# Moving work across the joint of an attention stage and a gated feed-forward stage

## The chip, the cores and the metric

One NeuronCore of a Trainium2 chip runs the whole program. The metric is the device time of one execution in microseconds (us); a profiled execution also has a trace, whose own clock starts with the first instruction. The engines work side by side and wait for one another by semaphores: TensorE (PE, with its weight loads as PEld), VectorE (DVE), ScalarE (ACT), GpSimd (POOL) and SyncE (SP, which here issues all DMAs). Each engine takes its own instructions strictly in the order in which they are written.

## The reference, cut to what matters

Four layers follow one another on 4 x 1024 tokens of 128 features; each is `x = layernorm(x + layer(x))`. The first is attention with 16 heads of 64, the second a gated feed-forward with two inner layers of 512 x 512, the third a state-space mixer, the fourth a ternary feed-forward. The change touches the end of the first layer and the beginning of the second:

```
out = softmax(q k^T / 8, masked) v        # per batch and head
x = layernorm(x + out @ Wo)
h = silu(x W1 * s1) * (x W2 * s2)         # gates
h = gelu(h H1 * t1); h = gelu(h H2 * t2)  # two inner layers
x = layernorm(x + (h W3) * s3)
```

## The kernel before, in words

Attention goes over 32 pairs (batch, two heads). A pair has two halves of its queries, c = 0 and c = 1. A step `score c j` of a pair makes the scores of 128 keys on TensorE, their exponentials on ScalarE (L433, four slots of SBUF) and the addition of the exponentials of two key blocks on GpSimd (`add`, L364): the running sum from which the softmax denominator comes. `pv c j` weighs the values, `drain` takes the result out of PSUM, `sum` makes the denominator on TensorE (L583) and its logarithm and exponential on ScalarE, `invert` the refined reciprocal on VectorE (L671, L675), `scale` the scaled output on GpSimd (L372). SP then writes it to the DRAM tensor `attended`, one `send` for each half of a pair. In `add`, c = 1 takes only the columns behind the mask: additions (1,4) to (1,7) are 1024, 768, 512 and 256 columns wide.

The order of all this is a written list: `MID` for most pairs, `LAST` for pair 31, `END` for what is left over. Every engine walks through the same list and does its own part of each step; a step that is not an engine's own is passed over. `-1` in a step means the second half of the pair before.

Into `LAST` three steps of the next stage are woven, one part for each engine. `project` multiplies the first chunk of 512 tokens with Wo on TensorE (64 matmuls of 128 columns, L936), rounds the five weight matrices on ScalarE (L879), makes the lower parts of three of them on VectorE (`weights_lo`, L1032: what the rounding lost), and adds the residual and takes mean and variance on VectorE (`norm1`, to L1048). `normed` takes the root of the variance on GpSimd (`power`, L823) and then normalises the tokens on VectorE in four pieces (L1053); on VectorE it also makes the lower parts of the last two weight matrices, f_hl (2048 columns) and f_w3l (512). `turned` transposes the normed tokens on TensorE (L944), rounds them on ScalarE (L884), makes their lower part on VectorE (`tokens_lo`, L1081) and copies the normed tokens on GpSimd (`keep`, L840).

The gated stage goes over eight chunks of 512 tokens. For each, TensorE makes eight units of gates (`gated`), four units of the first and four of the second inner layer (L952 to L954, 12 matmuls of 512 columns in a unit), and the output layer (L1006 to L1008). Between them ScalarE applies the function, GpSimd makes the upper half of the result (L833) and VectorE the lower (L1086). The projection and normalisation of chunk i + 1 are woven into chunk i: its `project` stands behind the last unit of the first inner layer. The buffer of the attended rows `f_ot` (2 MB) is single; SP loads chunk i + 1 into it when the projection of chunk i is done (`wo_done`), and the residual rows `f_xt` when their addition is done. The load of chunk 1 is the first instruction of `Gated.sync`, behind all sends of attention.

Of the kernel before, what the change touches and what calls it, by code (L numbers as in the profile page):

```python
# [12 lines left out]
ALU = mybir.AluOpType  # L13
# [7 lines left out]
BANK = 512  # L21
# [42 lines left out]
def attention_and_gated(nc, xT, wpk, ident, masks, pick, ot_d, following, x_tok, scales, s3, y_d):  # L64
# [11 lines left out]
    ITERS = BATCH * PAIRS  # L76
# [5 lines left out]
    ESLOTS = 4  # L82
# [22 lines left out]
    def ahead(kind, *at):  # L105
# [6 lines left out]
        score 0 0, max 1 6, max 1 7, score 0 1, pv -1 6, fold, pv -1 7, drain -1, score 0 2, pv 0 0, turn 1  # L112
        score 0 3, score 1 0, sum -1, pv 0 1, pv 0 2, pv 0 3, invert -1, drain 0, project, score 1 1, scale -1
        score 1 2, normed, score 1 3, pv 1 0, pv 1 1, pv 1 2, turned, score 1 4, score 1 5, pv 1 3, sum 0, invert 0
        pv 1 4, pv 1 5, scale 0, score 1 6, score 1 7
    """)
# [33 lines left out]
    def exp_no(g, c, j):  # L150
        return EXPS * g + 4 * c + j

    def add_no(g, c, j):
# [33 lines left out]
    with ExitStack() as ctx:  # L187
# [23 lines left out]
        e = sb("a_e", [P, ESLOTS, 2, BANK], F32)  # L211

        acc = sb("a_acc", [P, 2, 2, BANK], F32)
# [69 lines left out]
        def _(sp):  # L283
# [36 lines left out]
            following.outputs(sp)  # L320
            for g in (ITERS - 2, ITERS - 1):
                send(g - 1, 1)
                send(g, 0)
            send(ITERS - 1, 1)
# [6 lines left out]
        def _(pool):  # L331
# [42 lines left out]
            def steps(g, slot, items):  # L374
                for kind, *at in items:
                    if kind == "score" and at[1] > 0:
                        add(g, *at)
                    elif kind == "stage":
                        tokens_lo(at[0])
                    elif kind in ("normed", "turned"):  # L380
                        gated.gpsimd(pool, kind)
                    elif kind == "scale":
                        scale(g + min(at[0], 0), at[0] % 2)
                    elif kind == "split" and (not isinstance(g, int) or g + 2 < ITERS):
                        split_weights(g + 2, slot)
# [237 lines left out]
        def _(dve):  # L623
# [43 lines left out]
            def invert(g, c):  # L667
# [7 lines left out]
                dve.scalar_tensor_tensor(rs[:, c, :], pj[:, :], 2.0, inv[:, :], ALU.subtract, ALU.mult).then_inc(pj_free, 1)  # L675

            def steps(g, slot, items):
                for kind, *at in items:
                    if kind in ("project", "normed", "turned"):
                        gated.vector(dve, kind)  # L680
                    elif kind == "unit":
                        project_lo(g + 1, 1 - slot, at[0])
# [23 lines left out]
class Gated:  # L706


    def __init__(self, nc, ctx, given, ot_d, x_tok, scales, s3, ident, y_d, over, bank):
# [90 lines left out]

        def sync(sp):
            sp.wait_ge(wo_done, 1)
            sp.dma_start(ot[:, :, :], ot_d[1]).then_inc(given.ot_in, 16)
            sp.wait_ge(chain, 1)
            sp.dma_start(xt[:, :, :], x_tok[1]).then_inc(given.xt_in, 16)
            with sp.Fori(0, CHUNKS - 2) as i:

# [119 lines left out]
        def tensor(pe, part):  # L927
# [53 lines left out]
            def body(i, first, last):  # L981
                for k in range(KC, 3 * KC):
# [11 lines left out]
                    if k == KC and not first:  # L994
                        turn_back(i - 1)
                    if k == 2 * KC - 1 and not last:
                        project(i + 1)
# [21 lines left out]
            pe.wait_ge(raw_lo, 2)  # L1019
            gated(0, True)  # L1020
            pe.wait_ge(raw_lo, len(WEIGHTS))
            body(0, True, False)
# [5 lines left out]
        def vector(dve, part):  # L1028
# [98 lines left out]
            if part == "normed":  # L1127
                normed(r1, x1n, 0)
                weights_lo(3)
                weights_lo(4)  # L1130
                return
            if part == "turned":
                tokens_lo(0)
                return
            dve.wait_ge(c_in, 48)
# [7 lines left out]
            norm2(CHUNKS - 1)  # L1143

        self.load_constants, self.sync, self.gpsimd, self.scalar, self.tensor, self.vector = (
            load_constants, sync, gpsimd, scalar, tensor, vector)
# [1077 lines left out]
```

## Time and profile before

| | us |
|---|---|
| median of three runs | 2043.42 (2042.2 to 2047.28) |
| the profiled execution | 2043.29 |
| its span, first to last instruction | 2041.5 |
| PE busy | 1885.0 (92%) |
| POOL busy | 1279.1 (63%) |
| DVE busy | 1365.9 (67%) |
| ACT busy | 937.6 (46%) |

The profile of an execution consists of views: busy time of each engine, 40 slices of the span, the groups of instructions, the chain that ended last, and, asked for a stretch, the instructions in order of time, the waits, and busy time with the granted clock. Attention ends at about 1116 us of the span, the gated stage at about 1434 us. Ends of matmuls are modelled: a matmul of 512 columns is shown with some 0.39 us and followed by the next after 0.23.

### The profile page before, as it was taken

What the parts mean: (1) busy time and instruction counts of PE and PEld (TensorE: products, weight loads), DVE (VectorE), ACT (ScalarE), POOL (GpSimd) and SP (SyncE); (2) the same over time, 40 slices, a digit from 0 to 9 for tenths busy, and PEclk for the clock granted to TensorE, in tenths of its full rate; (3) what the DMA queues carried; (4) which work ended last, traced back from release to release, by engine and by line L of the source; (5) the groups of instructions that cost most, each with busy time, mean ns of one, the idle gap of its engine ahead of it and who ended that gap; (6) DMA issues with size and microseconds to landing.
All of it is one profiled execution on the core that took longest, in us unless ns stands there. A gap on an engine that the chain in (4) does not pass through costs nothing. (4 is left out here: it accounts for less than half of the span.)

```text
span 2041.5 us, 31785 instructions
## 1 busy us (share of the span) xinstructions
PE 1885.0 (92%) x10738; PEld 1112.7 (55%) x10738; DVE 1365.9 (67%) x1706; ACT 937.6 (46%) x1145; POOL 1279.1 (63%) x830
## 2 busy tenths in 40 slices
PE   7999999999999999999997999999479898888787
PEld 4555555555555555555554788787344453534346
DVE  5656566666666666666564344444389999999998
ACT  3455545545454545454544222332365646455334
POOL 5677777777777776767675222222056877768664
PEclk9999999999999999999999999999779999999899
DMA  2301010101010101010110212110334443344431
GB/s 97 121 32 47 31 46 31 46 31 46 31 46 31 46 31 46 31 46 31 46 63 16 93 57 98 51 51 10 100 115 147 143 156 135 134 142 166 146 103 62
DMA packets 49143, 148.20 MB, mean 73 GB/s; under 512 B 6274, under 2 KB 7042, under 8 KB 47684
## 3 DMA queue, kind: packets, MB, share of 16 engines
q1 hardware_dynamic: 49092, 147.55, 20.8%
q8 instruction: 28, 0.46, 0.1%
q14 instruction: 23, 0.19, 0.0%
HBM read 124.20 MB, written 23.33 MB: 72 GB/s over the span
## 5 line engine op out<-in xcount | busy, mean ns | idle before, releaser
L364 POOL TENSOR_TENSOR a_acc<-a_acc,a_e 128x1024 f32<-128x1024 f32 (+3 forms) x256 | 502.0, 1961 | 89.3 <-ACT a_e L433 77.9
L433 ACT ACTIVATE a_e<-a_bank 128x1024 f32<-128x1024 f32 (+3 forms) x384 | 345.8, 918 | 335.2 <-PE a_bank L556 180.3
L1644 POOL TENSOR_TENSOR m_hc<-m_hs,m_cs 128x1024 f32<-128x1024 f32 x128 | 302.1, 2370 | 155.2 <-DVE m_hs L2033 108.9
L571 PE MATMUL a_bank<-a_e,a_v 128*64 128x512 f32 (+3 forms) x1536 | 334.6, 549 | 0.4 <-ACT a_e L433 0.2
L2033 DVE TENSOR_TENSOR_SCAN m_hs<-m_pa,m_pb 128x1024 f32<-128x1024 f32 x128 | 292.4, 2285 | 8.2 <-issue 2.4
L651 DVE TENSOR_REDUCE a_part<-a_bank 128x2 f32<-128x1024 f32 (+3 forms) x256 | 252.2, 1017 | 55.0 <-PE a_bank L525 54.9
L364 POOL TENSOR_TENSOR a_acc<-a_e 128x1024 f32<-128x1024 f32 x64 | 153.2, 2394 | 208.7 <-ACT a_e L433 208.7
L1893 PE MATMUL m_py<-m_hc,m_idf 128*128 128x512 f32 x512 | 245.7, 604 | 0.0
L1676 ACT ACTIVATE m_pa<-m_dt,m_av 128x1024 f32<-128x1024 f32 x128 | 144.4, 1145 | 145.1 <-DVE m_hs L2033 144.6
L571 PEld LDWEIGHTS a_bank<-a_e,a_v 128*64 128x64 f32 x1536 | 95.8, 136 | 166.6 <-issue 110.3
L833 POOL TENSOR_SCALAR f_ah<-f_act 128x512 fp32r<-128x512 f32 x96 | 68.3, 711 | 160.5 <-ACT f_act L905 138.2
L550 PE MATMUL a_bank<-a_qh,a_kh 64*128 64x512 f32 (+3 forms) x768 | 168.7, 435 | 0.1
L651 DVE TENSOR_REDUCE a_nmc<-a_bank 128x2 f32<-128x1024 f32 x128 | 155.9, 1219 | 13.1 <-PE a_bank L525 13.0
L1881 PE MATMUL m_pb<-m_xs,m_sl 128*128 128x512 f32 x256 | 98.8, 468 | 67.5 <-DVE m_hs L2033 67.0
L2026 DVE TENSOR_TENSOR m_pb<-m_pb,m_dtx 128x1024 f32<-128x1024 f32 x128 | 154.6, 1208 | 4.0 <-PE m_pb L1881 3.8
L1086 DVE TENSOR_TENSOR f_al<-f_act,f_ah 128x512 fp32r<-128x512 f32 x96 | 68.0, 708 | 127.0 <-POOL f_ah L833 127.0
L1893 PEld LDWEIGHTS m_py<-m_hc,m_idf 128*128 128x128 f32 x512 | 99.8, 195 | 83.3 <-issue 71.9
L552 PE MATMUL a_bank<-a_ql,a_kh 64*128 64x512 f32 (+3 forms) x768 | 143.1, 368 | 0.0
L556 PE MATMUL a_bank<-a_mx,a_onr 64*128 64x512 f32 (+3 forms) x768 | 143.0, 368 | 0.0
L554 PE MATMUL a_bank<-a_qh,a_kl 64*128 64x512 f32 (+3 forms) x768 | 142.9, 368 | 0.0
L525 PE MATMUL a_bank<-a_kh,a_qh 64*128 64x512 f32 (+3 forms) x768 | 136.3, 418 | 1.5 <-ACT a_qh L414 0.8
L671 DVE TENSOR_TENSOR a_bank<-a_bank,a_inv 128x512 f32<-128x512 f32 x64 | 44.8, 700 | 124.8 <-ACT a_inv L441 124.8
(213 smaller groups left out, 3310.5 us busy)
## 6 DMA issues: line engine op xcount, KB each, us to landing
m_cs<-readout_rows SPq DMA_DIRECT2D x128, 512.0 KB, 3.7
a_xb<-in_xT SPq DMA_DIRECT2D x32, 512.0 KB, 4.1
attended<-a_ots SPq DMA_DIRECT2D x64, 256.0 KB, 2.0
f_ot<-attended SPq DMA_DIRECT2D x8, 2048.0 KB, 7.8
a_w<-in_wpk SPq DMA_DIRECT2D x32, 257.0 KB, 2.7
a_e<-in_xT SPq DMA_DIRECT2D x4, 512.0 KB, 8.0
f_xt<-in_x_tok SPq DMA_DIRECT2D x8, 256.0 KB, 7.6
f_raw<-in_w_hid SPq DMA_DIRECT2D x2, 1024.0 KB, 8.8
```

Of the source, the lines that this page charges most:

```text
L364: pool.tensor_tensor(acc[:, c, :, lo:BANK], before[:, :, lo:BANK], e[:, slot, :, lo:BANK], ALU.add).then_inc(add_done, 1)
L433: act.activation(e[:, slot, :, lo:BANK], ps[:, at, :, lo:BANK], ACT.Exp).then_inc(s_free, 1)
L550: pe.matmul(ps[:, at, h, lo:BANK], kh[rows, slot, keys], qh[rows, slot, queries], start=True, stop=False)
L552: pe.matmul(ps[:, at, h, lo:BANK], kh[rows, slot, keys], ql[rows, slot, queries], start=False, stop=False)
L556: m = pe.matmul(ps[:, at, h, lo:BANK], onr[rows, :], mx[rows, queries], start=False, stop=not diag)
L571: m = pe.matmul(po[h * DK:(h + 1) * DK, lo:BANK], v[:, slot, j, h * DK:(h + 1) * DK], e[:, exp_no(0, c, j) % ESLOTS, h, lo:BANK], start=(j ...
L651: dve.tensor_reduce(dst, pm[:, :, 0:width], AX.X, ALU.max, negate=True).then_inc(mx_free, 1)
L1644: pool.tensor_tensor(hc[:, s % HC, :], hs[:, s % HS, :], cs[:, s % CS, :], ALU.mult).then_inc(hc_done, 1)
L1676: act.activation(pa[:, s % PA, :], dt[:, b % 2, c, :], ACT.Exp, scale=av[:, c * NS + n:c * NS + n + 1]).then_inc(a_done, 1)
L1893: m = pe.matmul(py[:, half_of(half)], idf[:, :], hc[:, s % HC, half_of(half)], start=False, stop=(n == NS - 1))
L2026: dve.tensor_tensor(pb[:, s % PB, :], pb[:, s % PB, :], dtx[:, b % 2, c, :], ALU.mult).then_inc(px_done, 1)
L2033: dve.tensor_tensor_scan(hs[:, s % HS, :], pa[:, s % PA, :], pb[:, s % PB, :], 0.0, ALU.mult, ALU.add).then_inc(scan_done, 1)
```

## The change

The step `normed` goes to directly behind `project` in the list `LAST`. Only GpSimd and VectorE have a part in it: GpSimd's root now comes ahead of addition (1,1), the scaling of the pair before and addition (1,2). The lower parts of the last two weight matrices go from `normed` to behind `tokens_lo` in `turned`. The additions (1,6) and (1,7) of the last pair are made by VectorE (`late_add`). The projection of chunk 1 goes from the inner layers of chunk 0 to behind its gates. The two loads for chunk 1 become a function of their own, `load_second`, that SP calls behind the send of the second half of pair 30, the last but one, and ahead of the two sends of pair 31.

```
-        score 0 3, score 1 0, sum -1, pv 0 1, pv 0 2, pv 0 3, invert -1, drain 0, project, score 1 1, scale -1
-        score 1 2, normed, score 1 3, pv 1 0, pv 1 1, pv 1 2, turned, score 1 4, score 1 5, pv 1 3, sum 0, invert 0
-        pv 1 4, pv 1 5, scale 0, score 1 6, score 1 7
+        score 0 3, score 1 0, sum -1, pv 0 1, pv 0 2, pv 0 3, invert -1, drain 0, project, normed, score 1 1
+        scale -1, score 1 2, score 1 3, pv 1 0, pv 1 1, pv 1 2, turned, score 1 4, score 1 5, pv 1 3, sum 0
+        invert 0, pv 1 4, pv 1 5, scale 0, score 1 6, score 1 7
...
+    def on_vector(g, c, j):
+        return isinstance(g, int) and g == ITERS - 1 and c == 1 and j >= 6
...
             following.outputs(sp)
-            for g in (ITERS - 2, ITERS - 1):
-                send(g - 1, 1)
-                send(g, 0)
+            send(ITERS - 3, 1)
+            send(ITERS - 2, 0)
+            send(ITERS - 2, 1)
+            gated.load_second(sp)
+            send(ITERS - 1, 0)
             send(ITERS - 1, 1)
...
-                    if kind == "score" and at[1] > 0:
+                    if kind == "score" and at[1] > 0 and not on_vector(g, *at):
                         add(g, *at)
...
+            def late_add(g, c, j):
+                lo = first_lo(c, j)
+                dve.wait_ge(s_free, exp_no(g, c, j) + 1)
+                dve.wait_ge(add_done, add_no(g, c, j))
+                dve.tensor_tensor(acc[:, c, :, lo:BANK], acc[:, c, :, lo:BANK], e[:, exp_no(0, c, j) % ESLOTS, :, lo:BANK],
+                                  ALU.add).then_inc(add_done, 1)
...
+                    elif kind == "score" and on_vector(g, *at):
+                        late_add(g, *at)
...
-        def sync(sp):
+        def load_second(sp):
             sp.wait_ge(wo_done, 1)
             sp.dma_start(ot[:, :, :], ot_d[1]).then_inc(given.ot_in, 16)
             sp.wait_ge(chain, 1)
             sp.dma_start(xt[:, :, :], x_tok[1]).then_inc(given.xt_in, 16)
+
+        def sync(sp):
             with sp.Fori(0, CHUNKS - 2) as i:
...
-                    if k == 2 * KC - 1 and not last:
+                    if k == 2 * KC - 1 and not first and not last:
                         project(i + 1)
...
             gated(0, True)
+            project(1)
             pe.wait_ge(raw_lo, len(WEIGHTS))
...
             if part == "normed":
                 normed(r1, x1n, 0)
-                weights_lo(3)
-                weights_lo(4)
                 return
             if part == "turned":
                 tokens_lo(0)
+                weights_lo(3)
+                weights_lo(4)
                 return
```

## Rows read from the trace of the kernel before

**Rows 1.** Timeline of TensorE: start us, us, instruction, count, idle before and releaser.
```profile
1101.60 1.09 PE L944 MATMUL a_bank<-f_idf,f_x1n 128*128 128x128 f32 x4 [6.85 <-DVE f_x1n L1053]
...
1114.84 1.08 PE L583 MATMUL a_bank<-a_acc,a_ones 128*64 128x512 f32 x4 [2.47 <-POOL a_acc L364]
...
1122.13 0.40 PE L954 MATMUL a_bank<-f_x1h,f_w12l 128*128 128x512 f32 x1
1125.53 0.48 PE L952 MATMUL a_bank<-f_ah,f_hh 128*128 128x512 f32 x1 [3.00 <-DVE f_al L1086]
...
1127.06 0.63 PE L952 MATMUL a_bank<-f_ah,f_hh 128*128 128x512 f32 x1
...
1130.04 0.53 PE L953 MATMUL a_bank<-f_al,f_hh 128*128 128x512 f32 x1
...
1138.10 0.40 PE L954 MATMUL a_bank<-f_ah,f_hl 128*128 128x512 f32 x1
1138.34 7.31 PE L936 MATMUL a_bank<-f_wo,f_ot 128*128 128x128 f32 x64
1145.40 0.48 PE L952 MATMUL a_bank<-f_ah,f_hh 128*128 128x512 f32 x1
```

**Rows 2.** Timeline of GpSimd through the joint.
```profile
1091.42 2.37 POOL L364 TENSOR_TENSOR a_acc<-a_e 128x1024 f32<-128x1024 f32 x1 [10.30 <-ACT a_e L433]
1093.74 1.27 POOL L372 TENSOR_TENSOR a_ots<-a_ou,a_rs 128x512 f32<-128x512 f32 x1
1094.96 2.34 POOL L364 TENSOR_TENSOR a_acc<-a_acc,a_e 128x1024 f32<-128x1024 f32 x1
1097.26 1.03 POOL L823 TENSOR_TENSOR f_rstd<-f_ve,f_half 128x4 f32<-128x4 f32 x1
1098.26 2.34 POOL L364 TENSOR_TENSOR a_acc<-a_acc,a_e 128x1024 f32<-128x1024 f32 x1
1101.65 3.08 POOL L840 TENSOR_SCALAR f_x<-f_x1n 128x512 f32<-128x512 f32 x1 [1.05 <-DVE f_x1n L1053]
1106.16 4.32 POOL L364 TENSOR_TENSOR a_acc<-a_acc,a_e 128x1024 f32<-128x1024 f32 x2 [1.43 <-ACT a_e L433]
1111.34 1.27 POOL L372 TENSOR_TENSOR a_ots<-a_ou,a_rs 128x512 f32<-128x512 f32 x1 [0.86 <-DVE a_rs L675]
...
1118.82 1.28 POOL L372 TENSOR_TENSOR a_ots<-a_ou,a_rs 128x512 f32<-128x512 f32 x1 [4.13 <-DVE a_rs L675]
```

**Rows 3.** Timeline of VectorE through the joint.
```profile
1091.26 0.17 DVE L1048 TENSOR_SCALAR f_ve<-f_mv 128x4 f32<-128x4 f32 x1
1098.33 3.13 DVE L1053 TENSOR_SCALAR f_x1n<-f_r,f_mv,f_rstd 128x128 f32<-128x128 f32 x4 [6.90 <-POOL f_rstd L823]
1101.38 2.28 DVE L1032 TENSOR_TENSOR f_hl<-f_raw,f_hh 128x2048 fp32r<-128x2048 f32 x1
1103.58 0.68 DVE L1032 TENSOR_TENSOR f_w3l<-f_raw,f_w3h 128x512 fp32r<-128x512 f32 x1
```

**Rows 4.** Timelines of VectorE and GpSimd at the start of the mixer.
```profile
1453.17 1.26 DVE L2076 TENSOR_TENSOR m_wzl<-m_hc,m_wzh 128x256 fp32r<-128x256 f32 x1
1454.35 1.25 DVE L2078 TENSOR_TENSOR m_wdl<-m_pa,m_wdh 128x256 fp32r<-128x256 f32 x1
...
1453.09 2.25 POOL L1652 TENSOR_SCALAR m_sl<-m_hs 128x1024 fp32r<-128x1024 f32 x2 [10.02 <-DMA m_hs<-in_sel]
```

**Rows 5.** Timeline of TensorE, chunk 7: the first matmul of its second inner layer.
```profile
1418.54 0.48 PE L952 MATMUL a_bank<-f_ah,f_hh 128*128 128x512 f32 x1 [2.40 <-DVE f_al L1086]
```

**Rows 6.** Busy time by stretch: PE, PEld, DVE, ACT, POOL, clock, DMA, GB/s.
```profile
1128.00:1130.00 2.00, 2.00 (x6) 1.58 (x5) 0.00 (x0) 0.14 (x1) 0.00 (x0) 0.50 0.81 330
...
1418.00:1421.00 3.00, 2.46 (x11) 2.04 (x12) 0.39 (x1) 0.00 (x0) 0.00 (x0) 1.00 0.23 87
```

**Rows 7.** DMA issues, 1090 to 1190 us: KB each, median us to landing.
```profile
f_ot<-attended SPq DMA_DIRECT2D x3, 2048.0 KB, 7.7
attended<-a_ots SPq DMA_DIRECT2D x3, 256.0 KB, 2.0
```

More of the change, by code:

```diff
@@ L1143, in vector @@
             norm2(CHUNKS - 1)
+        self.load_second = load_second
         self.load_constants, self.sync, self.gpsimd, self.scalar, self.tensor, self.vector = (
```

## The prediction

> **What bounds the kernel now.** I read the busy slices first: TensorE is at 9 tenths or more all through attention and the gated chunks but for one slice, 1072 to 1123 us, at 7 tenths: the joint between the two. The waits of that stretch come next, and then the timelines of its engines. TensorE stands still there three times: 6.85 us before the transposes of the normed tokens, 2.47 us before the last denominator sum, 3.00 us before the first inner layer [rows 1]. The first is a queue on GpSimd: the variance is ready at 1091.43 [rows 3], but the root stands behind two additions and a scaling and runs at 1097.26 [rows 2]. The second is GpSimd too: its additions (1,4) to (1,7) and a scaling end last [rows 2]. The third is the splitting of the gated products, with nothing for TensorE beside it; behind it the clock is at half speed (0.50 [rows 6]). What comes after the joint is bound by TensorE in the gated chunks and later by other engines, and starts when the joint ends: a microsecond won up to there should be a microsecond of the end.
>
> **The change, part by part.** All times on the clock of the trace; "sum" is the start of the last denominator sum, 1114.84 before [rows 1].
>
> *Root behind the projection.* The root now starts when the variance is there, some 0.1 us behind 1091.43 (the transposes started 0.14 behind the last normed piece): 1091.5. Nothing on GpSimd is taken away up to addition (1,3); the root only changes places. By start to start of [rows 2]: root 1.00, so addition (1,1) at 1092.51; 2.32, scaling at 1094.83; 1.22, addition (1,2) at 1096.05; then 2.34 and the 0.14 that two dependent additions show between them (4.32 for the pair at 1106.16, of 2.36 and 1.82), addition (1,3) at 1098.53, ending at 1100.87. The delay of the scaling by 1.1 us makes the send of pair 30's second half later, which nobody awaits but the load moved behind it (below).
>
> Naively the normed tokens would follow the root at once, at 1092.6, 5.7 us earlier. They don't: the first of the four pieces before took until 1100.68 because an addition of GpSimd had started 0.07 us ahead of it; four pieces took 3.13 us [rows 3]. The same happens with addition (1,1). And now GpSimd isn't idle behind that addition. Where VectorE and GpSimd both have SBUF work queued, they take turns: two VectorE subtractions of 256 columns took 1.26 and 1.25 us, each ending 0.27 us behind one of two GpSimd instructions [rows 4]. So piece 1 ends at 1094.9, piece 2 behind the scaling at 1096.2, piece 3 behind addition (1,2) at 1098.5, and piece 4 gets into the 0.14 gap ahead of the dependent addition (1,3): 1098.8. The transposes start 0.14 later, 1098.96 against 1101.60: 2.6 us, not 5.7.
>
> *Weight splits behind the token split.* The two subtractions (2.28 and 0.68 us [rows 3]) go from before the transposes' consumers to behind them. They kept GpSimd's copy of the tokens waiting: 3.08 us, from 1101.65 to 0.48 behind the end of the second subtraction at 1104.26 [rows 2, 3]; before, that was free, as GpSimd then idled 1.43 us for the exponential. Now GpSimd has no idle time, and each microsecond of these subtractions is on its path. Ledger: addition (1,3) ends 1100.87; copy 0.62 (0.48 and the 0.14 that runs before the port), 1101.5; subtractions 2.20 and 0.60 (start to start and end to end), 1104.3; addition (1,4), 2.36 less the 0.14 that a waiting instruction has behind it, 1106.5; addition (1,5) 1.96, 1108.5. The exponential of (1,4) is there: 4.56 us behind the transposes before (1106.16 against 1101.60), so 1103.5 now, even with the slow clock.
>
> The second subtraction went ahead of the copy although the copy had been waiting for 1.9 us [rows 2, 3]. The Trainium skill ("SBUF — State Buffer", Who interferes with whom) has it that issue order decides who blocks. By that, addition (1,4), issued by about 1103.5, would go ahead of the second subtraction, which would fall into the gap before addition (1,5), and the sum would come 0.4 us earlier; the row says otherwise, and I go by the row.
>
> *Two last additions on VectorE.* GpSimd loses additions (1,6) and (1,7). It does the scaling at once: the reciprocal was there 9.74 us behind the transposes (1111.34), so 1108.7 now at the worst, against 1108.5 for the end of addition (1,5); scaling ends 1109.8 to 1110.0. The first addition on VectorE (two SBUF operands of 512 columns) awaits addition (1,5) by semaphore, so the scaling, next in GpSimd's own queue, has started: it ends 0.53 behind it (twice the 0.27 of 256 columns), 1110.4; the second, 256 columns, 0.68 - 0.27 = 0.41 and 0.03 for the wait on itself, 1110.8; sum 0.14 later, 1110.95. No row shows additions of both engines at once: if they don't exclude each other, both are done about 1.1 us behind addition (1,5), 1109.6. I take the shared value, as both nearest cases [rows 3, 4] wait. The gain at the sum is 1114.84 - 1110.95 = 3.9 us, and all of it is set by one ledger of GpSimd's work and VectorE's two-operand work; when exactly the pieces get in hardly alters its end.
>
> *Second projection ahead of the inner layers.* From the sum to the last matmul of the gates (1122.13) nothing changes: it moves to 1118.2. The projection, 7.06 us (1138.34 to 1145.40 [rows 1]), follows directly instead of the 3.16 us wait (3.00, and 0.16 by which a matmul's modelled end, 0.39, exceeds the pace of 0.23). The splits need only until 3.2 us behind the gates, so the projection hides them wholly; and without that wait I expect no fall of the clock, which cost 7 matmuls x (0.43 - 0.23) + 0.15 at the edges = 1.55 us [rows 1]. What is late next: at its old place the projection covered the way of the last output of layer 1 through ScalarE, GpSimd and VectorE. Chunk 7 has no projection there and shows the price, 2.40 idle, 2.56 by the pace, and the clock stays at 1.00 behind it [rows 5, 6]. So 3.16 + 1.55 - 2.56 = 2.15 us gained; if the clock falls behind the new wait as behind the old one, 0.6. VectorE's normalisation of chunk 1 starts earlier against TensorE, and its transposes were not waited for before.
>
> *The load moved ahead of the last sends.* It is issued behind the send of pair 30's second half: scaling done 1096.1, 2.0 for the send, 7.7 for the load [rows 7]: lands by 1106, needed at 1118.5. Free, 12 us to spare. The condition it asks for (first projection done, 1089) is long met, and the sends behind it wait for later work anyway.
>
> **Sum.** 3.9 + 2.15 = 6.0 us. The profiled execution took 2043.29 us, its span 2041.5 and 1.8 around it, 0.1 below the median of 2043.42: forecast 2037.3 us.
>
> **Rivals.**
> (a) *The engines don't exclude each other for additions, or the pieces get through sooner and the weight splits are hidden.* Then the ledger has no 2.8 of subtractions, and the additions of VectorE run beside the scaling: addition (1,5) 1105.7, sum 1107.0, 7.8 + 2.15 = 9.95 us, 2033.3. For: no row has that pair. Against: the 3.08 us copy and [rows 4]. The Trainium skill ("SBUF — State Buffer", Who interferes with whom) has a VectorE instruction with two SBUF inputs contend with any GpSimd one that reads SBUF; no run here shows that pair yet.
> (b) *The clock falls behind the new 2.56 us wait*, as it did behind 3.16: 4.45 us gained, 2038.8. Against: chunk 7; for: one instance only.
> (c) *The fourth piece loses the 0.14 gap* and waits for addition (1,3), 1101.0: the transposes are 0.4 earlier than before, the reciprocal at 1110.9 leads the scaling, sum 1113.4: 1.4 + 2.15, 2039.8.
> (d) *Slower: the load is late.* SP works in order; if in effect it gets to the load only behind the last send, as before, then the scaling ends 5.26 behind the sum (1118.82 + 1.28 - 1114.84), 1116.2, +2.0 + 7.7 = 1125.9. TensorE then stands 7.4 us before the projection, more than the 6.0 won: 2044.7. It decides from a landing at 1124.5 on. Against it the 12 us of slack.
>
> **How the numbers follow.** Forecast 0.46, (a) 0.15, (b) 0.20, (c) 0.13, (d) 0.06. About 0.3%, 6.1 us here, is what a measurement can tell from no change; the forecast lies on that bound, so half of its chance counts as faster: 0.23 + 0.15 = 0.38; within 0.3%: 0.23 + 0.20 + 0.13 = 0.56; slower 0.06 (most of (d)). The range from 2033.3 (a) to 2041, a little beyond (c), leaves out (d) and the tails.
>
> **What would show it.** Root at about 1091.5 and four stretched pieces of the normed tokens, each ending just behind a GpSimd instruction; unstretched pieces, done by 1094, show (a). GpSimd without idle time from 1091 to the scaling, the hidden-weight subtraction among its additions. The last sum 3.9 us earlier; the projection right behind the gates at full clock; a wait of 2.4 us before layer 2 of the first chunk, which is new. A wait before the projection shows (d). The forecast is wrong as a whole if the stretch from the sum to layer 2 is not 2 us shorter, or if a later stage gives the time back.

## The result, and the profile after

The changed kernel took 2040.11 us (median of 17 runs, 2038.57 to 2043.1), the kernel before 2044.94 in the same comparison: a ratio of 0.9974, interval 0.9966 to 0.9981. It is faster by 4.8 us, or 0.26%; the forecast was 6.0 us. The profiled execution took 2039.16 us, its span 2037.3; before, 2043.29 and 2041.5. The busy times of the page have hardly moved:

```profile
PE 1887.4 (93%) x10738; PEld 1114.1 (55%) x10738; DVE 1373.5 (67%) x1708; ACT 939.2 (46%) x1145; POOL 1275.7 (63%) x828
```

GpSimd has two instructions fewer and VectorE two more; what changes is the waiting.

Stages before the joint differ from profile to profile, so times in this part are compared by their distance from one event that the change leaves alone, the first matmul of the first projection: 1081.65 before, 1081.40 after, and from 1080.01 to 1083.56 in the profiles below. A time of after plus 0.25 is thus on the clock of before.

TensorE's timeline after, the lines that answer to [rows 1]:

```profile
1098.67 0.93 PE L960 MATMUL a_bank<-f_idf,f_x1n 128*128 128x128 f32 x4 [4.19 <-DVE f_x1n L1070]
...
1110.38 1.08 PE L588 MATMUL a_bank<-a_acc,a_ones 128*64 128x512 f32 x4 [1.58 <-DVE a_acc L686]
...
1117.67 0.39 PE L970 MATMUL a_bank<-f_x1h,f_w12l 128*128 128x512 f32 x1
1117.90 7.30 PE L952 MATMUL a_bank<-f_wo,f_ot 128*128 128x128 f32 x64
1124.96 0.48 PE L968 MATMUL a_bank<-f_ah,f_hh 128*128 128x512 f32 x1
...
1138.81 0.47 PE L968 MATMUL a_bank<-f_ah,f_hh 128*128 128x512 f32 x1 [2.41 <-DVE f_al L1103]
1139.12 0.40 PE L969 MATMUL a_bank<-f_al,f_hh 128*128 128x512 f32 x1
...
1140.24 0.63 PE L970 MATMUL a_bank<-f_ah,f_hl 128*128 128x512 f32 x1
...
1143.23 0.40 PE L968 MATMUL a_bank<-f_ah,f_hh 128*128 128x512 f32 x1
```

The wait before the transposes has gone from 6.85 to 4.19 us, that before the last sum from 2.47 to 1.58, now for an addition of VectorE (L686). The wait of 3.00 before the first inner layer is gone: the projection starts 0.23 behind the last matmul of the gates, and layer 1 follows it without a wait. In its place stands the wait of 2.41 before layer 2. From 1139.82 to 1143.23 matmuls follow each other at 0.43 instead of 0.23 us.

GpSimd and VectorE in the joint, after, answering to [rows 2, 3]:

```profile
1091.31 1.03 POOL L839 TENSOR_TENSOR f_rstd<-f_ve,f_half 128x4 f32<-128x4 f32 x1 [10.44 <-DVE f_ve L1065]
1092.31 2.35 POOL L369 TENSOR_TENSOR a_acc<-a_e 128x1024 f32<-128x1024 f32 x1
1094.63 1.26 POOL L377 TENSOR_TENSOR a_ots<-a_ou,a_rs 128x512 f32<-128x512 f32 x1
1095.85 4.89 POOL L369 TENSOR_TENSOR a_acc<-a_acc,a_e 128x1024 f32<-128x1024 f32 x2
1100.71 0.62 POOL L856 TENSOR_SCALAR f_x<-f_x1n 128x512 f32<-128x512 f32 x1
1103.08 4.85 POOL L369 TENSOR_TENSOR a_acc<-a_acc,a_e 128x1024 f32<-128x1024 f32 x2 [1.75 <-ACT a_e L438]
1107.88 1.27 POOL L377 TENSOR_TENSOR a_ots<-a_ou,a_rs 128x512 f32<-128x512 f32 x1
```

```profile
1092.37 6.15 DVE L1070 TENSOR_SCALAR f_x1n<-f_r,f_mv,f_rstd 128x128 f32<-128x128 f32 x4 [1.21 <-POOL f_rstd L839]
...
1100.88 2.59 DVE L1049 TENSOR_TENSOR f_hl<-f_raw,f_hh 128x2048 fp32r<-128x2048 f32 x1
1103.39 2.85 DVE L1049 TENSOR_TENSOR f_w3l<-f_raw,f_w3h 128x512 fp32r<-128x512 f32 x1
...
1107.00 0.69 DVE L680 SCALAR_TENSOR_TENSOR a_rs<-a_bank,a_inv 128x512 f32<-128x512 f32 x1
1108.03 2.20 DVE L686 TENSOR_TENSOR a_acc<-a_acc,a_e 128x512 f32<-128x512 f32 x2 [0.34 <-POOL a_acc L369]
```

The root starts at 1091.31. The four normed pieces need 6.15 us for what takes 1.11 alone (the copy experiment below), because GpSimd's additions and scaling run between them; the last ends at 1098.53. GpSimd then does wait, 1.75 us for an exponential. The subtraction f_w3l, 0.68 us in [rows 3], stretches to 2.85. And the two late additions take 2.20 us beside the scaling that starts 0.15 us ahead of them.

Busy time by stretch, after (us, PE, PEld, DVE, ACT, POOL, granted clock, DMA share, GB/s): the new wait's stretch and, for comparison, the same wait in chunk 7, which had one before too [rows 5, 6].

```profile
1139.00:1142.00 3.00, 3.00 (x10) 2.34 (x10) 1.69 (x10) 0.00 (x0) 1.00 (x1) 0.64 0.32 87
1415.00:1418.00 3.00, 3.00 (x14) 2.41 (x13) 0.00 (x0) 0.69 (x1) 0.55 (x1) 1.00 0.00 0
```

The clock fell behind the new wait (0.64 over the stretch, 1.2 GHz in part of it) and not behind the one in chunk 7.

| us from the start of the first projection | before | after | gain | forecast |
|---|---|---|---|---|
| last normed piece done | 19.81 | 17.13 | 2.7 | 2.7 |
| last denominator sum | 33.19 | 28.98 | 4.2 | 3.9 |
| from that to layer 2 | 30.56 | 28.43 | 2.1 | 2.15 |
| third projection (chunk 2's) | 96.24 | 91.46 | 4.8 | 6.0 |

4.2 + 2.1, less 1.5 for the eight slow matmuls behind the new wait, is 4.8, as the medians have it, and the trace has it all before the third projection. That the two agree to a tenth is in part luck: the spans of the two profiles differ by 4.2, and for the kernels below the medians gained between 0.4 us more and 2.5 us less than this distance. So a distance says what an edit does in the joint, and the medians what is left of it at the end.

### The profile page after: what moved, and what is told of

Read it like the earlier page. It is cut to its first block and busy times, and to the rows that moved or that the text cites. A ratio compares the mean times of both kernels' runs of the same rounds, so it can differ in the third digit from the quotient of the medians.

```text
span 2037.3 us, 31785 instructions
## 1 busy us (share of the span) xinstructions
PE 1887.4 (93%) x10738; PEld 1114.1 (55%) x10738; DVE 1373.5 (67%) x1708; ACT 939.2 (46%) x1145; POOL 1275.7 (63%) x828
## 5 line engine op out<-in xcount | busy, mean ns | idle before, releaser
L369 POOL TENSOR_TENSOR a_acc<-a_acc,a_e 128x1024 f32<-128x1024 f32 x254 | 500.7, 1971 | 89.6 <-ACT a_e L438 78.2
L921 ACT ACTIVATE f_act<-a_bank,f_sc 128x512 f32<-128x512 f32 x64 | 44.2, 691 | 172.7 <-PE a_bank L970 147.3
```

The lines of the kernel that those rows point to most:

```text
L369: pool.tensor_tensor(acc[:, c, :, lo:BANK], before[:, :, lo:BANK], e[:, slot, :, lo:BANK], ALU.add).then_inc(add_done, 1)
```

## The experiments

All kernels are the changed kernel with the edit shown; the two repeats at the end are unaltered copies. The table has three distances of each profile, then the times; "sum" is the last denominator sum, and the clock column names the waits (us) behind which TensorE ran at half speed after the transposes; "last chunk" is the wait of 2.40 or 2.41 before layer 2 of chunk 7. Each ratio is to the kernel before in the same comparison, whose median lay between 2043.64 and 2044.94 us.

| kernel | first projection to sum | sum to layer 2 | first to third projection | half speed behind | median us | ratio to before |
|---|---|---|---|---|---|---|
| before | 33.19 | 30.56 | 96.24 | 3.00 | | |
| after | 28.98 | 28.43 | 91.46 | 2.41 | 2040.11 | 0.9974 (0.9966 to 0.9981) |
| split projection | 29.15 | 25.91 | 87.55 | last chunk | 2037.55 | 0.9964 (0.9952 to 0.9977) |
| projection at old place | 29.42 | 29.02 | 90.95 | last chunk | 2041.68 | 0.9983 (0.9974 to 0.9993) |
| last additions on GpSimd | 30.24 | 29.15 | 91.89 | 2.87 (sum) | 2040.27 | 0.9974 (0.9964 to 0.9984) |
| copy behind root | 30.66 | 29.70 | 92.85 | 5.91 (sum) | 2040.82 | 0.9988 (0.9976 to 1.0) |
| scaling behind additions | 28.00 | 28.43 | 88.90 | none | 2037.15 | 0.9968 (0.9957 to 0.9979) |
| weight splits later | 29.48 | 28.43 | 90.37 | none | 2039.89 | 0.9976 (0.9965 to 0.9987) |
| short joint | 26.40 | 29.83 | 88.71 | 4.11 (sum) | 2037.34 | 0.9969 (0.9958 to 0.9979) |
| short joint, split | 26.39 | 31.12 | 89.99 | 4.11 (sum), 1.98, last chunk | 2039.86 | 0.9978 (0.9969 to 0.9987) |
| split, scaling behind | 28.18 | 25.78 | 86.45 | last chunk | 2034.72 | 0.9954 (0.994 to 0.9968) |
| load behind sends | 29.43 | 38.58 | 100.50 | 7.88 | 2049.33 | 1.0029 (1.0019 to 1.004) |
| after, again | 28.97 | 28.44 | 91.42 | 2.41 | 2040.79 (one run) | |
| split, scaling behind, again | 28.19 | 25.78 | 86.44 | none | 2031.23 (one run) | |

### The projection, in two halves

```
-            def project(n):
+            def project(n, tiles=range(TILES)):
...
-                for t in range(TILES):
+                for t in tiles:
...
+                    if k == 2 * KC - 1 and first:
+                        project(1, range(2, TILES))
...
-            project(1)
+            project(1, range(2))
```

> The changed kernel with the second chunk's projection in two halves: two token tiles (3.5 us) behind the gates, two at the old place behind the first inner layer. Theory (the projection can cover only one of two waits of TensorE, 3.16 us before layer 1 and 2.56 us before layer 2, and the clock falls behind the one left open): each half is longer than the wait it covers, so both waits go, the clock stays full from the gates to layer 2, and the time falls by 2.56 + 1.5 = 4.1 us against the changed kernel, 9 us against the kernel before. Rival (the wait only moves on, to the transposes of chunk 1, as the projection ends later): layer 2 starts 2.5 us earlier, but a wait of that size appears before the transposes, and the time stays that of the changed kernel.

TensorE's timeline of this kernel, the two halves and the inner layers behind them:

```profile
1117.83 3.73 PE L952 MATMUL a_bank<-f_wo,f_ot 128*128 128x128 f32 x32
1121.46 0.47 PE L969 MATMUL a_bank<-f_ah,f_hh 128*128 128x512 f32 x1
...
1132.73 3.73 PE L952 MATMUL a_bank<-f_wo,f_ot 128*128 128x128 f32 x32
1136.22 0.48 PE L969 MATMUL a_bank<-f_ah,f_hh 128*128 128x512 f32 x1
```

Neither inner layer waits any more, and the clock stays up through the chunk. The third projection comes 3.9 us earlier than in the changed kernel: 2.5 of it is the wait, 1.5 the clock. So both gaps were only 2.4 to 3.2 us deep, and one projection of 7.1 us can fill the two. At the end less is left: the median is 7.1 us below the kernel before, against 4.8, where 9 were expected. In this profile half speed behind the wait of the last chunk took 1.5, and the intervals of the two ratios overlap.

### The projection at its old place

```
-                    if k == 2 * KC - 1 and not first and not last:
+                    if k == 2 * KC - 1 and not last:
...
-            project(1)
```

> The changed kernel with the second chunk's projection back behind the first inner layer; the loads stay early. Theory (two gains that add up: 4.2 us in attention's end, 2.1 us less the 1.5 of the clock by the projection): the last sum stays at 1110.4 us, the 3.0 us wait before layer 1 is back, the one before layer 2 is gone; the clock falls behind the 3.0 us wait. 0.6 us slower than the changed kernel, some 4 faster than before. Rival (the projection's move carries the gain): the time goes back to within 1 us of the kernel before.

TensorE's timeline and the stretch behind the wait (columns as above):

```profile
1123.67 0.47 PE L968 MATMUL a_bank<-f_ah,f_hh 128*128 128x512 f32 x1 [3.00 <-DVE f_al L1102]
```

```profile
1126.00:1129.00 3.00, 3.00 (x15) 2.40 (x14) 0.69 (x1) 0.69 (x1) 0.62 (x1) 1.00 0.02 5
```

The wait of 3.00 is back to the hundredth, but the clock that fell behind it in [rows 6] stays up here. The sum to layer 2 takes 29.02 us: 1.54 less than before, 0.59 more than after. In this profile the move is therefore worth 0.6 us (3.16 against 2.56 of waiting), and the rest of its 2.15 is the clock. The sum comes 0.44 later than after although this edit leaves everything ahead of it alone; the experiment with the weight splits shows why. The median is 3.0 us below the kernel before, where some 4 were expected, and doesn't tell this kernel from the changed one.

### The last additions on GpSimd

```
-        return isinstance(g, int) and g == ITERS - 1 and c == 1 and j >= 6
+        return False
```

> The changed kernel with the additions (1,6) and (1,7) back on GpSimd. Theory (the two engines take turns at SBUF, so VectorE's additions wait for the scaling and only their shorter duration is won): scaling 1.27 and additions 2.13 behind addition (1,5), last sum 1.0 us later than in the changed kernel, 1111.4; time 1.0 us longer. Rival (the second engine runs beside the first, and the scaling is hidden): 2.2 us longer.

GpSimd's timeline, then VectorE's and TensorE's:

```profile
1101.98 2.74 POOL L856 TENSOR_SCALAR f_x<-f_x1n 128x512 f32<-128x512 f32 x1
1104.68 4.76 POOL L369 TENSOR_TENSOR a_acc<-a_acc,a_e 128x1024 f32<-128x1024 f32 x2
1109.41 1.26 POOL L377 TENSOR_TENSOR a_ots<-a_ou,a_rs 128x512 f32<-128x512 f32 x1
1110.63 2.12 POOL L369 TENSOR_TENSOR a_acc<-a_acc,a_e 128x512 f32<-128x512 f32 x2
```

```profile
1104.16 1.09 DVE L1049 TENSOR_TENSOR f_w3l<-f_raw,f_w3h 128x512 fp32r<-128x512 f32 x1
```

```profile
1112.90 1.08 PE L588 MATMUL a_bank<-a_acc,a_ones 128*64 128x512 f32 x4 [2.87 <-POOL a_acc L369]
```

The sum comes 1.26 us later than after, near the 1.0 expected: on GpSimd the two additions wait for the whole scaling, 1.22, and take 2.12. The other 0.25 stands already before the scaling, where the copy took 2.74 us; from the end of the pair of additions to the sum it is 3.46 us here and 2.45 after, 1.0 apart. Here the wait of 2.87 is followed by half speed in the gates, and that of 2.40 isn't. The medians can't separate this kernel from the changed one; the 1.0 rests on the profile.

### The copy of the tokens directly behind the root

```
             if part == "normed":
                 power(4)
+                keep(LN)
                 return
             if part == "turned":
-                keep(LN)
                 return
```

> The changed kernel with GpSimd's copy of the normed tokens directly behind the root, so that GpSimd waits while VectorE normalises, and nothing of GpSimd stands between the four pieces. Theory (ledger: the end of the joint is the sum of GpSimd's work and VectorE's two-operand work, and early transposes alone gain nothing): the four pieces take 1.1 us instead of 6.15, the transposes start at 1094.6 instead of 1098.7, TensorE has no 4.2 us wait and no slow clock, and yet the last sum is later by 1 to 2 us, as GpSimd lost 1.2 us of waiting and the weight splits still stand among its additions. Rival (the path goes through the transposes, TensorE and the exponentials): the last sum comes 3 to 4 us earlier.

The copy waits for the normed tokens, so GpSimd leaves VectorE alone while they are made. VectorE, GpSimd and TensorE:

```profile
1090.99 1.11 DVE L1070 TENSOR_SCALAR f_x1n<-f_r,f_mv,f_rstd 128x128 f32<-128x128 f32 x4 [1.20 <-POOL f_rstd L839]
```

```profile
1095.22 3.32 POOL L377 TENSOR_TENSOR a_ots<-a_ou,a_rs 128x512 f32<-128x512 f32 x1
1098.50 9.72 POOL L369 TENSOR_TENSOR a_acc<-a_acc,a_e 128x1024 f32<-128x1024 f32 x4
```

```profile
1110.67 1.98 PE L588 MATMUL a_bank<-a_acc,a_ones 128*64 128x512 f32 x4 [5.91 <-DVE a_acc L686]
```

The pieces take 1.11 us instead of 6.15, and the transposes come 4.2 us earlier against the first projection (13.06 instead of 17.27). The sum nevertheless comes 1.7 us later: the work of GpSimd has only been pushed behind, where the weight splits stretch the scaling to 3.32 and four additions stand in a row. With early transposes the sum hangs on GpSimd's additions: VectorE stood idle 7.78 us for them. The interval of the ratio reaches 1.0, so the medians hardly tell this kernel from the one before.

### The scaling behind the late additions

```
                 pool.wait_ge(po_free, sum_no(g, c) + 1)
+                if isinstance(g, int) and g == ITERS - 1 and c == 0:
+                    pool.wait_ge(add_done, add_no(g, 1, 7) + 1)
```

> The changed kernel with one wait more: GpSimd's scaling of pair 31's first half waits for VectorE's last addition, so that nothing of GpSimd runs beside the two additions of VectorE. Theory (they took 2.20 us because the scaling had started first): the two take 0.68 + 0.41 + 0.03 = 1.1 us, and the last sum comes 1.1 us earlier against the start of the first projection, 27.9 us behind it instead of 29.0. Rival (2.20 us is what two additions over four slots cost VectorE): no change at the sum.

VectorE's and TensorE's timeline:

```profile
1107.49 1.22 DVE L688 TENSOR_TENSOR a_acc<-a_acc,a_e 128x512 f32<-128x512 f32 x2 [0.36 <-POOL a_acc L369]
```

```profile
1108.86 1.08 PE L590 MATMUL a_bank<-a_acc,a_ones 128*64 128x512 f32 x4 [0.61 <-DVE a_acc L688]
```

Without the scaling beside them the late additions take 1.22 us instead of 2.20, and the sum comes 0.98 earlier. So GpSimd's scaling and VectorE's additions do exclude each other. The wait of 2.40 before layer 2 is there, at full clock behind it, which gives the other 1.6 us of this profile.

### The weight splits behind the output products

```
                 tokens_lo(0)
-                weights_lo(3)
-                weights_lo(4)
                 return
...
             products(0, True)
+            weights_lo(3)
+            weights_lo(4)
```

> The changed kernel with the two subtractions that make the lower parts of the last two weight matrices behind the products of the first gates, where VectorE stood idle in the changed kernel from 1120.9 to 1129.6 us and GpSimd too. Theory (the path goes from the normed tokens over TensorE and the exponentials to the scaling; the subtractions lay in GpSimd's wait for the exponential, 1.75 us, and lengthened only the pair of additions by 0.5): the pair of additions takes 4.3 instead of 4.85, the scaling waits for the reciprocal instead, the last sum comes at most 0.2 us earlier. Rival (the ledger of the prediction: every microsecond of the subtractions is on the path): 2 to 2.8 us earlier.

GpSimd's timeline:

```profile
1103.21 4.31 POOL L369 TENSOR_TENSOR a_acc<-a_acc,a_e 128x1024 f32<-128x1024 f32 x2 [1.91 <-ACT a_e L438]
1108.38 1.26 POOL L377 TENSOR_TENSOR a_ots<-a_ou,a_rs 128x512 f32<-128x512 f32 x1 [0.86 <-DVE a_rs L680]
```

The pair of additions takes 4.31 instead of 4.85, and the sum is no earlier, even 0.5 later: the scaling now waits 0.86 for the reciprocal. With the splits off GpSimd's path the chain through the transposes, TensorE and ScalarE is last. The 2 to 2.8 us that the ledger would have given don't exist.

The 0.5 comes from the clock. Behind the transposes TensorE is at half speed for a while, but not equally long in each profile. The same stretch, 21.3 to 22.0 us behind the first projection, in the changed kernel and then in this one (columns as above):

```profile
1102.70:1103.40 0.70, 0.70 (x9) 0.31 (x9) 0.70 (x2) 0.59 (x2) 0.32 (x1) 1.00 1.04 445
```

```profile
1102.70:1103.40 0.70, 0.70 (x10) 0.32 (x6) 0.00 (x0) 0.42 (x1) 0.19 (x1) 0.50 1.12 468
```

The projection at its old place and the load behind the sends keep the splits where the changed kernel has them, and their clock in this stretch was 0.57 and 0.52. Their pair of additions ends as in the changed kernel, 26.52 us behind the first projection against 26.53, but the reciprocal comes 0.6 later and the scaling waits 0.4 for it. Their sums stand at 29.42 and 29.43, beside 29.48 here. So at an equally late rise of the clock taking the splits out is worth nothing, and 0.4 of the 4.2 us that the changed kernel gains at the sum hang on its early rise, which both of its profiles show (sums at 28.98 and 28.97).

### All of it together, whole and with the split projection

The short joint has the edits of the copy, the weight splits and the scaling, and gives four additions to VectorE (`j >= 4` instead of `j >= 6`). The second kernel adds the split projection.

> The changed kernel with four edits: GpSimd's copy behind the root, the weight splits behind the products, the scaling behind the last additions, and additions (1,4) to (1,7), four instead of two, on VectorE. Theory (two ends must both be shortened: the transposes, and GpSimd's and VectorE's shared work, in which a VectorE addition of 1024 columns holds SBUF for 1.1 us and one of GpSimd for 2.3): transposes 5 us earlier, no 4.2 us wait of TensorE, last sum 25.5 to 26 us behind the start of the first projection instead of 29.0, 3 us earlier, and as much at the end. Rival (the copy behind the root costs GpSimd the microsecond that it gains, as in the single edit): no more than 1 us.

> The same with the second chunk's projection in two halves, behind the gates and behind the first inner layer. Theory: both gains add up: 3 us at the last sum and 2.56 at the second inner layer, with no place left in the first chunk where the clock could fall: 5.5 us less than the changed kernel, 10 to 11 less than the kernel before. Rival (the weight splits, now behind the products, hold back the first inner layer, as the half projection covers only 3.5 us): a wait of up to 1.5 us before layer 1, 4 us less than the changed kernel.

TensorE's timeline of the short joint, then of that with the split projection:

```profile
1108.99 1.97 PE L590 MATMUL a_bank<-a_acc,a_ones 128*64 128x512 f32 x4 [4.11 <-DVE a_acc L688]
```

```profile
1122.45 0.50 PE L971 MATMUL a_bank<-f_ah,f_hh 128*128 128x512 f32 x1 [1.98 <-DVE f_w3l L1054]
```

The sum comes 2.6 us earlier, and half of that is lost at once: the wait has moved to the sum (4.11), the clock falls there, and the sum to layer 2 takes 1.4 us more. With the split projection the weight splits, now behind the products, are late for layer 1. This was expected as its rival, and the kernel is no faster than the changed one. The short joint alone has a median 6.3 us below the kernel before; its interval overlaps that of the changed kernel.

### The two edits that act on different waits

The split projection and the scaling behind the additions, nothing else.

> The changed kernel with two edits that each measured faster in a profile: chunk 1's projection in two halves (two tiles behind the gates, two behind the first inner layer), and the scaling of the last pair's first half made to wait for addition (1,7). Nothing of the computation is left out. Theory (the two act on different waits and add up): last sum 28.0 us behind the start of the first chunk's projection (28.98 in the changed kernel, -1.0); no wait above 0.5 us before layer 1 nor before layer 2 of the first chunk, so the stretch from the sum to layer 2 is 25.9 us as with the split alone; the third projection (chunk 2's) 86.6 us behind the first (91.46 in the changed kernel, 87.55 with the split alone). Time: 1.0 + 2.5 + about 0.7 of clock on average = 4.2 us under the changed kernel, 2035.9, ratio to the kernel before 0.9955. Rival (they don't add: with the sum earlier the half projection of 3.5 us no longer covers the splits of the gated products or the weight splits): a wait of 0.5 to 2 us before layer 1, with the clock at half speed behind it, the third projection at 87.6 or later, ratio 0.9965 to 0.9975.

TensorE's timeline:

```profile
1110.64 1.08 PE L590 MATMUL a_bank<-a_acc,a_ones 128*64 128x512 f32 x4 [0.79 <-DVE a_acc L688]
...
1118.16 3.73 PE L954 MATMUL a_bank<-f_wo,f_ot 128*128 128x128 f32 x32
1121.65 0.48 PE L971 MATMUL a_bank<-f_ah,f_hh 128*128 128x512 f32 x1
...
1136.42 0.48 PE L971 MATMUL a_bank<-f_ah,f_hh 128*128 128x512 f32 x1
```

They add up: 0.8 at the sum, 2.65 from there to layer 2, 1.5 of clock, together 5.0 at the third projection. 2034.72 us is 9.1 below the kernel before in its comparison (2043.78), against 4.8 for the changed kernel. The intervals of the two ratios, from two comparisons, just touch at 0.9966 to 0.9968; the single run of the repeat below, 2031.23 against 2043.28, points the same way.

### The load behind the last sends

```
-            gated.load_second(sp)
             send(ITERS - 1, 0)
             send(ITERS - 1, 1)
+            gated.load_second(sp)
```

> The changed kernel with the two loads of chunk 1 put behind both sends of the last pair, as they were before the change; all else as changed. Theory (the load needs its new place once the projection stands behind the gates): the last send is issued about 4 us behind the last sum, the load of the attended rows right behind it, some 5 us behind the sum, and lands 8 us later, 13 us behind the sum; the projection could start 7.5 us behind the sum, so TensorE waits 5 to 6.5 us before it, by the load. All of it is lost, with up to 1.5 us of slow clock behind the wait: 2045 to 2047.5 us, ratio 1.0005 to 1.0015, slower than or equal to the kernel before. Rival (the load starts or lands sooner than that, or later stages take the wait back): a wait under 2 us before the projection, ratio below 0.9985.

SyncE's timeline of the changed kernel, of this one, and TensorE's of this one:

```profile
1098.00 0.35 SPq L817 DMA_DIRECT2D f_ot<-attended  x1
...
1109.18 6.84 SPq L306 DMA_DIRECT2D attended<-a_ots  x2
```

```profile
1118.43 0.34 SPq L817 DMA_DIRECT2D f_ot<-attended  x1
```

```profile
1126.61 9.43 PE L952 MATMUL a_bank<-f_wo,f_ot 128*128 128x128 f32 x64 [7.88 <-DMA f_ot<-attended]
```

In the changed kernel the load goes ahead of both sends of the last pair. Here it is issued 20 us later, the projection waits 7.88 us for it and then runs at half speed for part of its 64 matmuls (9.43 us instead of 7.30). The way from the sum to layer 2 is 10.2 us longer: 7.9 of waiting, 2.1 of slow matmuls, and the edges. At the third projection it is 9.0: 0.45 comes on top at the sum, and the 1.5 behind the wait before layer 2 are missing here. The kernel is slower than before. The wait is 1.4 longer than the bound I gave: the load's issue stood 7.4 us behind the sum, where I had put 5.

### The changed kernel and the best one, again

> The changed kernel once more, unaltered, for a second profile of it: does the clock fall behind a wait by the kernel or by the execution? In the first profile it fell behind the 2.41 us wait before layer 2 of the first chunk and not behind the 2.40 wait of the last chunk. Theory (it falls in some executions and not in others, whatever the kernel): of seven profiles with that first wait only one showed the fall, so most likely no slow matmuls behind either wait now, layer 2 to the third projection 1.5 us shorter, and the third projection 90.0 us behind the first instead of 91.46. Rival (the kernel's own timing decides): again 8 slow matmuls behind the first wait, none behind that of the last chunk, 91.4 us.

> The kernel with the split projection and the late scaling once more, unaltered, for a second profile of it. In its first profile the clock fell behind the 2.40 us wait of the last chunk (7 slow matmuls, 1.47 us), as it did in the other kernels that lack the wait in the first chunk (four of five), and in none of the seven that have it. Theory (by the execution): the fall need not come back; 4 of 12 profiles showed it behind that wait. Rival (what the kernel did before decides): again 7 or 8 slow matmuls behind the 2.40 wait of the last chunk. In both cases the third projection stands 86.5 us behind the first.

TensorE's timeline of the changed kernel's second profile:

```profile
1140.12 0.48 PE L968 MATMUL a_bank<-f_ah,f_hh 128*128 128x512 f32 x1 [2.41 <-DVE f_al L1103]
...
1141.48 0.63 PE L970 MATMUL a_bank<-f_ah,f_hl 128*128 128x512 f32 x1
```

The fall behind the new wait came back: 8 slow matmuls again, 91.42 us to the third projection. My theory, that it was one chance in seven, missed here. The best kernel's fall in the last chunk did not come back, and for that wait the theory held. So neither "by the kernel" nor "by the execution" covers both, and the cause stays open.

## Why the prediction was right or wrong

**Root and normed pieces: right.** Four stretched pieces, each ending among GpSimd's instructions, done at 1098.78 on the clock of before (forecast 1098.8), transposes 2.7 us earlier and not 5.7. The fourth piece got into the gap ahead of addition (1,3), so rival (c) did not happen. That the root's move makes the rest of the 4.2 at the sum, some 2.8 beside 1.0 of the late additions and 0.4 of the clock, is read from the transposes; no kernel without this move was run. The copy experiment shows both sides of the taking of turns: 1.11 us alone, 6.15 beside GpSimd.

**The ledger up to the scaling: the time about right, a step of it wrong.** I wrote that GpSimd would have no idle time and that each microsecond of the two subtractions would be on its path. GpSimd idled 1.75 us ahead of addition (1,4); f_hl was hidden in that idle time but for its end, and taking both subtractions away gave nothing at the sum. Hundredths decide which of the two happens. Nine profiles have the same work up to there. In four of them (split projection, last additions on GpSimd, both of the best kernel) f_hl starts 0.02 to 0.15 us ahead of the copy, the copy takes 2.65 to 2.74 us and GpSimd has no idle time, as the ledger had it; in the other five f_hl starts 0.02 to 0.33 behind the copy, and GpSimd idles 1.6 to 1.9 us. Yet the pair of additions ends only 0.2 us apart, 26.5 us behind the first projection in the five and 26.7 to 26.8 in the four. The end came out close to the forecast, addition (1,5) at 1108.18 against 1108.5, because two paths end nearly together: the reciprocal at 1107.69 and the pair of additions at 1107.93, both on the clock of after. I had both, the reciprocal with 1108.7 at the worst, and still wrote that one ledger sets the whole gain.

**Which goes first, the subtraction or the addition: wrong.** In [rows 2, 3] f_w3l went ahead of a copy that had been waiting for 1.9 us, and I went by that row. After, addition (1,4) starts at 1103.08, f_w3l at 1103.39, and f_w3l ends at 1106.24, in the gap before addition (1,5). With the last additions on GpSimd f_w3l (1104.16) came behind the copy issued at 1101.98 and ahead of the addition issued at 1104.68. The sum came 0.3 us earlier than the forecast, but not by this step: the projection at its old place and the load behind the sends have f_w3l in the same gap and their sums at 29.4, 0.1 later than the forecast. The difference is the clock behind the transposes, which I had taken over from the kernel before, and whose early rise was luck here. The Trainium skill ("SBUF — State Buffer", Who interferes with whom) has issue order decide who blocks. These two profiles agree with it, and so do f_hl and the copy in the nine above; the single row of before doesn't, and remains unexplained.

**The late additions: right.** 2.20 us beside the scaling, 1.22 without: of my two bounds I took the shared one, and it held. Rival (a) is refuted in its first condition, engines that don't exclude each other. Its second, hidden weight splits, came about for f_hl, but not its 1105.7 for addition (1,5): that ran ahead of the exponential, which I myself had put at 1103.5, and with the 4.32 of the pair behind it addition (1,5) can't end before 1107.8. The Trainium skill ("SBUF — State Buffer", Who interferes with whom) has a VectorE instruction with two SBUF inputs contend with a GpSimd one that reads SBUF. The additions agree with it, 0.98 us longer beside the scaling than without, and so did the subtractions of [rows 4] before the change.

**The second projection: the waits right, the clock wrong.** No wait before layer 1, 2.41 before layer 2, and 2.13 us from the sum to layer 2 against 2.15. The failed step is "the clock stays at 1.00 behind it". It was taken from one instance, chunk 7, and the changed kernel showed half speed in both of its profiles: 1.5 us, the event of rival (b), which I gave 0.20. Counted as forecast, 6.0 + 0.3 at the sum - 1.5 of clock is the 4.8 measured; rival (b) had 4.45. So what happened is rival (b), and the number lies above its 4.45 by the luck of the early clock at the sum. The 1.55 that I counted on the other side, for the fall behind the old wait, was as uncertain: the same wait with the projection at its old place had none.

**The load: right, and it was needed.** Issued at 1098.00, 20 us ahead of the projection. Rival (d) didn't happen; with the load where it was, its mechanism is there with a wait of 7.88 us against the 7.4 worked out, and 2.1 more as the projection runs at half speed in part.

**What I had not looked for.** The projection was moved whole from one gap into another. Split in two it covers both, and the scaling put behind the additions costs nothing that these profiles show, as TensorE waits for no load in either of them. Together they give 4.2 us more than the change itself.

## What to carry to other kernels

When a block of work on the bound engine is moved into a wait, look at what it covered where it was, and ask whether half of it is enough for either place. When two engines exclude each other, serving one earlier only moves the other's work behind; follow both queues to the next common wait before a gain is counted, and look for a piece with slack, here the scaling, that can yield. A clock change seen behind one instance of a wait is not a price: put it into the range and not into the sum, unless several profiles of the same place show it.

## What the runs showed of the hardware

A wait of 2.40 us of TensorE, the same wait for the same product, was followed by half speed in some profiles and by full speed in others. In the first chunk that was so in 2 profiles of 8, both of the changed kernel itself. In the last chunk it was so in 4 of 14: all four lack the wait before layer 2 of the first chunk, and none of the eight profiles that have that wait showed it. But two others that lack it, the kernel before and the second profile of the best kernel, did not show it either. A wait of 1.98 us was followed by half speed, one of 3.00 once and once not. The length of the wait alone doesn't decide it; what does stays open. The cost behind these waits was the same each time, 7 or 8 matmuls of 512 columns and about 1.5 us. Behind the waits of 2.87 to 5.91 us at the sum it was 0.7 to 1.6 us up to the end of the gates, and behind the one of 2.47 in the kernel before there was none.

In the rows of the joint GpSimd's instructions and VectorE's normed pieces, two-operand subtractions and late additions excluded each other: the one that started second was late by the rest of the other. Which one that is can hang on hundredths. f_hl started 0.02 us behind the copy in one profile and 0.02 us ahead of it in another; the copy took 0.61 us in the first and 2.74 in the second.
